# Low halves of four queries moved from GpSimd to VectorE, and two more heads in sixteen scored from split operands

## Chip, cores and metric

One NeuronCore of a Trainium2 chip runs the whole program in one launch. The metric is the device time of that launch in microseconds (us). Three runs of the kernel before gave 2055.65, 2057.89 and 2059.12 us, a median of 2057.89 us.

## What is computed

A two-layer block over x of shape 64 x 32 x 512 (64 sequences of 32 tokens, width 512), all in float32. The part that matters here is the attention of the first layer:

```
q, k, v = x @ Wq.T, x @ Wk.T, x @ Wv.T        # 32 query heads, 8 key/value heads, width 128
q, k    = rope(rmsnorm(q)), rope(rmsnorm(k))
kc, vc  = k_cache[block_table], v_cache[block_table]   # 16 pages of 32 keys for each sequence
scores  = q . [kc, k] / sqrt(128), masked by the sequence's length      # 544 keys
o       = softmax(scores) . [vc, v];  out = o @ Wo.T
```

It is followed by a folded product with a ternary matrix and, in the second layer, a LoRA mixture and a quantised feed-forward. Neither is touched.

## The kernel before

Three phases follow each other: the projections (to some 620 us), the attention (to some 1875 us) and the second layer. Only the attention changes.

**Units.** Attention works in units: one key/value head of one sequence, that is four query heads times 32 tokens (128 rows) against 544 keys. There are 512 units, 8 to a sequence; 16 units (two sequences) are a pair, 32 units a tile of `pipeline`. All engines run the same software pipeline (`pipeline` and `lagged`): each engine has a list of (stage, lag), and in step s each stage works on unit s - lag, in the order of the list. Below, "step n" is the step in which unit n's scores are masked (L992). Numbers of units are taken modulo 16 where nothing else is said. In step n:

- PE (`score`, L1140 and on) scores unit n, turns the probabilities of unit n - 3 (L1172) and weighs the values of unit n - 4 (L1191). Scores have a single pair of PSUM banks, so scoring unit n waits until unit n - 1 is masked (`wait(pe, masked, n)`). After unit 3 come 32 short products with the new values of the pair before; once in a tile, in step 7 of its first pair, the output projection L1218.
- DVE masks unit n, inverts the sums of unit n - 1, makes k_lo of unit n + 2 (L1011), and normalises unit n - 1 (L1003, L1004).
- ACT copies turned probabilities out of PSUM (L1086), exponentiates unit n (L1057), makes k_hi of unit n + 3 (L1068), and, where n is a multiple of 4, q_hi of the group of four units n + 4 to n + 7 (L1079).
- GpSimd, one step later, makes q_lo of this group (L954), and at every eighth unit gathers the values of a coming sequence with four indirect DMAs (L943, L945). In its list `low_queries` stands ahead of `load_values`.

**Whole and split units.** A whole unit is scored with two float32 products straight from q_seq and k_seq (L1162). A split unit is scored with six fp32r products of the parts k_hi, k_lo, q_hi, q_lo (L1158); its keys have to be cut by ACT (k_hi) and DVE (k_lo), its queries by ACT (q_hi) and GpSimd (q_lo), for the units of a group from its first split one to its last (`group_heads`). `WHOLE` names the whole units: 0, 6, 7, 8 and 9 of 16, so that 11 are split.

**Loads.** SP loads the keys of a sequence from `load_keys`: the queries (L877), the new keys (L879), the mask (L881) and 16 pages of 128 KB (L885). All but the queries count on one semaphore, 18 loads (`K_LOADS`). They go into the buffer of the sequence before last, once all its units are masked: that is at the end of mask 7 for a sequence that begins with unit 0, and of mask 15 for one that begins with unit 8. Who waits for all of these is, on ACT, `high_keys` of the sequence's first split unit:

```python
if not any(is_split(u) for u in range(unit // HK * HK, unit)):
    wait(act, k_loaded[par], loads_into(tile, unit) * 16 * K_LOADS)
```

`load_values` waits, in front of its gathers, for the units that last used the buffer: `wait(pool, pv_done, unit_count(tile, unit) - HK)`, that is until PE has weighed the values of unit 7 (or 15), which it does in step 11 (or 3).

Of the kernel before, what the change touches and what calls it, by code (L numbers as in the profile page):

```python
# [33 lines left out]
HQ, HK = 32, 8  # L34
# [663 lines left out]
def attention_phase(nc, io, keep, dram, w, raw):  # L698
    with ExitStack() as ctx:
# [14 lines left out]
        LAST = FIRST + KEYS  # L714
        SLOTS = 4
        SPLITS, KEYS_AHEAD, QUERIES_AHEAD = 2, 3, 4
        WHOLE = (0, 6, 7, 8, 9)
        PAIR = 2 * HK
        QUADS = PAIR // OG
        ident = keep["ident"]  # L720
# [204 lines left out]
        @block.gpsimd  # L925
        def _(pool):

            pool.iota(w["expert_i"][:, :], [[1, EXPERTS]], base=0, channel_multiplier=0).then_inc(experts_counted, 1)
            nc.gpsimd.tensor_copy(rows_now[:, 1, :], value_rows[:, CH:2 * CH]).then_inc(rows_set, 1)
            values = io["v_cache"].rearrange("a t h d -> (a t) (h d)")  # L930

            def load_values(tile, unit):
                if unit % HK:
                    return
                par = unit // HK % 2
                b = seq_of(tile, unit)

                at = unit // HK % BPT
                if first_sequence(tile, unit):
                    return  # L940
                wait(pool, pv_done, unit_count(tile, unit) - HK)
                pool.wait_ge(rows_set, b)
                nc.gpsimd.tensor_copy(rows_now[:, (at + 1) % BPT, :], value_rows[:, bass.ds((b + 1) * CH, CH)]).then_inc(rows_set, 1)  # L943
                for c in range(CH):
                    nc.gpsimd.indirect_dma_start(v_seq[par][:, c, :], None, values,  # L945
                                                 bass.IndirectOffsetOnAxis(rows_now[:, at, c:c + 1], 0)).then_inc(v_loaded[par], 16)

            def low_queries(tile, unit):
                if unit % OG:
                    return  # L950
                par, h, slot = unit // HK % 2, unit % HK, unit // OG % 2
                first, last = group_heads(unit)
                pool.wait_ge(q_hi_made, group_count(tile, unit) + 1)
                nc.gpsimd.tensor_tensor(q_lo[:, slot, first:last, :], q_seq[par][:, h + first:h + last, :],  # L954
                                        q_hi[:, slot, first:last, :].bitcast(F32), ALU.subtract).then_inc(q_lo_made, 1)

            pipeline(pool, TILES, UNITS, [(low_queries, HK - QUERIES_AHEAD), (load_values, HK // 2)])
            pool.wait_ge(f_hi_made, 1)
            nc.gpsimd.tensor_tensor(keep["folded_lo"][:, :, :], keep["folded"][:, 0:2, :], keep["folded_hi"][:, :, :].bitcast(F32), ALU.subtract)

        @block.vector
        def _(dve):
            def make_constants(tile, unit):
                if not isinstance(tile, int) or tile:
                    return
                shape = [P, TILES, EXPERTS]
                if unit == UNITS - 3:
                    nc.vector.memset(w["magic"][:, :], ROUND_MAGIC)
                    nc.vector.memset(w["minus_magic"][:, :], -ROUND_MAGIC)
                    dve.wait_ge(experts_counted, 1)  # L970
                    dve.wait_ge(lang_loaded, 16)
                    nc.vector.tensor_copy(w["expert"][:, :], w["expert_i"][:, :]).then_inc(constant_step, 1)
                    nc.vector.tensor_copy(w["lang"][:, :], w["lang_i"][:, :]).then_inc(constant_step, 1)
                if unit == UNITS - 2:
                    dve.wait_ge(constant_step, 2)
                    nc.vector.tensor_tensor(w["bias"][:, :, :], w["lang"][:, :].unsqueeze(2).broadcast_to(shape),
                                            w["expert"][:, :].unsqueeze(1).broadcast_to(shape), ALU.is_equal).then_inc(constant_step, 1)
                if unit == UNITS - 1:
                    dve.wait_ge(constant_step, 3)
                    nc.vector.tensor_scalar(w["bias"][:, :, :], w["bias"][:, :, :], LANG_BIAS, None, ALU.mult)  # L980

            def await_scores(tile, unit):

                par, n = unit // HK % 2, unit_count(tile, unit)
                if unit % HK == 0:
                    wait(dve, k_loaded[par], loads_into(tile, unit) * 16 * K_LOADS)
                dve.wait_ge(scores_done, n + 1)
                nc.vector.memset(tick[:, :], 0.0)

            def mask_and_max(tile, unit):  # L990
                par, s = unit // HK % 2, unit % SLOTS
                nc.vector.tensor_tensor_reduce(scored[:, unit % 2, :], scores[:, FIRST:LAST], mask[par][:, :],  # L992
                                               -SCALE, 3.0e38, ALU.add, ALU.min, top[:, s:s + 1]).then_inc(masked, 1)

            def invert(tile, unit):
                n, s = unit_count(tile, unit), unit % SLOTS
                dve.wait_ge(exped, n + 1)
                nc.vector.reciprocal(inverse[:, s:s + 1], total[:, s:s + 1]).then_inc(inverted, 1)

            def normalise(tile, unit):  # L1000
                n, s = unit_count(tile, unit), unit % SLOTS
                dve.wait_ge(inverted, n + 1)
                nc.vector.tensor_scalar(new_probs[:, unit // OG % 2, unit % OG, :], probs[:, s, CACHE:KEYS], inverse[:, s:s + 1], None, ALU.mult)  # L1003
                nc.vector.tensor_scalar(probs[:, s, 0:CACHE], probs[:, s, 0:CACHE], inverse[:, s:s + 1], None, ALU.mult).then_inc(normed, 1)  # L1004

            def low_keys(tile, unit):
                if not is_split(unit):
                    return
                par, h, slot = unit // HK % 2, unit % HK, split_slot(unit)
                dve.wait_ge(k_hi_made, split_count(tile, unit) + 1)  # L1010
                nc.vector.tensor_tensor(k_lo[:, slot, :].rearrange("p (j t) -> p j t", t=PSIZE), k_seq[par][:, :, h, :],  # L1011
                                        k_hi[:, slot, :].bitcast(F32).rearrange("p (j t) -> p j t", t=PSIZE), ALU.subtract).then_inc(k_lo_made, 1)

            def scale_weights(tile, unit):
                i = part_at(tile, unit, 0)
                if i is None:
                    return
                if i == 0:
                    nc.vector.tensor_copy(w["ffn"][:, :], keep["ffn_words"][:, :].bitcast(I8)).then_inc(ffn_made, 1)
                name, (which, k) = parts[i]  # L1020
                if name == "wide":
                    return
                part = part_of(raw[name], name, (which, k))
                scales = w["s_gate_up"][:, which, :].unsqueeze(1).broadcast_to([P, 2, INTER]) if name == "gate_up" else w["s_down"][:, :]
                dve.wait_ge(scales_loaded, 16 * 3)
                nc.vector.tensor_tensor(part, part, scales, ALU.mult).then_inc(w_scaled, 1)

            def low_weights(tile, unit):
                i = part_at(tile, unit, 2)
                if i is None:  # L1030
                    return
                name, at = parts[i]
                dve.wait_ge(w_hi_made, i + 1)
                nc.vector.tensor_tensor(part_of(w[f"{name}_lo"], name, at), part_of(raw[name], name, at),
                                        part_of(w[f"{name}_hi"], name, at).bitcast(F32), ALU.subtract).then_inc(w_lo_made, 1)

            def keep_last_outs(tile, unit):

                if not last_visit(tile, unit):
                    return  # L1040
                dve.wait_ge(pv_done, unit_count(tile, unit) + 1)
                for bank in range(OG // 2, OG):
                    for half in range(2):
                        dst, src = heads_of(bank, BPT - 2 + half, half)
                        ins = nc.vector.tensor_copy(dst, src)
                    ins.then_inc(outs_kept, 1)

            pipeline(dve, TILES, UNITS, [(await_scores, HK), (mask_and_max, HK), (invert, HK + 1), (low_keys, HK - 2), (normalise, HK + 1), (scale_weights, 0), (low_weights, 0), (make_constants, 0), (keep_last_outs, HK + 4)])

        @block.scalar  # L1050
        def _(act):
# [801 lines left out]
```

## Time and profile before

| | |
|---|---|
| median of three runs | 2057.89 us |
| the profiled execution's own time | 2060.57 us |
| its span, first to last instruction | 2058.7 us |
| granted TensorE clock, mean | 0.992 |
| busy: PE, DVE, ACT, GpSimd | 97%, 77%, 77%, 37% |
| attention: first to last of the 512 masks | 625.84 to 1869.84 us, 2.43 us each |

The span is the time of one profiled execution on the core; some 2 us lie around it. Busy time is summed over stages with different limits, so these shares say which engine is full, not what a stage waits for. Rows are lines of the trace: start, duration, engine, line, operation, output <- input. Releasers in brackets are inferred.

### The profile page before, as it was taken

To read this page: it belongs to the slowest core of one execution; us is meant where nothing else is said; L and a number is where in the kernel's file an instruction comes from. 1 tells how busy PE (TensorE), PEld (TensorE's weight loads), DVE (VectorE), ACT (ScalarE), POOL (GpSimd) and SP (SyncE) were. 2 spreads that over 40 slices of the span, in tenths; PEclk is the share of its full clock that TensorE was granted. 3 is DMA by queue.
4 is the path that set the end of the run, shared out by engine and by line. 5 is a ranking of instruction groups with operands and counts; after the bars stand their busy time and mean duration, and the time that the engine had idled before them with its cause. 6 is when DMAs were issued, how large, how long until landed. Compare 5 with 4: busy or idle time off the path is not lost. (4 is left out here: it accounts for less than half of the span.)

```text
span 2058.7 us, 51070 instructions
## 1 busy us (share of the span) xinstructions
PE 2004.1 (97%) x15056; PEld 1816.5 (88%) x15056; DVE 1593.6 (77%) x4871; ACT 1580.7 (77%) x3838; POOL 769.9 (37%) x955
## 2 busy tenths in 40 slices
PE   7999999999998999999999999999999999998998
PEld 6888888888887999999999999999999999998997
DVE  2678787777767877878878878878878878875997
ACT  4378888888877887888887887888888878875564
POOL 0067666666663333333332333332332332330000
PEclk9999999999998999999999999999999999999999
DMA  6644434433367877877977878888878888781111
GB/s 188 186 137 127 121 113 127 124 113 103 103 184 236 279 266 251 296 267 250 296 264 257 290 260 268 279 263 276 271 264 283 265 261 292 255 284 50 42 52 47
DMA packets 344560, 426.60 MB, mean 207 GB/s; under 512 B 31953, under 2 KB 279633, under 8 KB 344466
## 3 DMA queue, kind: packets, MB, share of 16 engines
q1 hardware_dynamic: 307072, 292.95, 45.6%
q0 software_dynamic: 36288, 132.14, 19.0%
q8 instruction: 44, 0.72, 0.1%
q10 hardware_dynamic: 1106, 0.38, 0.1%
q14 instruction: 50, 0.41, 0.1%
HBM read 370.68 MB, written 54.67 MB: 207 GB/s over the span
## 5 line engine op out<-in xcount | busy, mean ns | idle before, releaser
L992 DVE CUSTOM_DVE_ANT_0 scored<-scores,mask_rows 128x544 f32<-128x544 f32 x512 | 368.0, 719 | 228.7 <-issue 215.9
L1191 PE MATMUL outs<-probs_t,v_seq 128*128 128x128 f32 x4096 | 541.2, 275 | 1.0 <-DMA v_seq<-in_v_cache,rows_now 1.0
L1191 PEld LDWEIGHTS outs<-probs_t,v_seq 128*128 128x128 f32 x4096 | 497.9, 192 | 1.3 <-issue 1.2
L954 POOL TENSOR_TENSOR q_lo<-q_seq,q_hi 128x256 fp32r<-128x256 f32 (+2 forms) x128 | 142.4, 1113 | 763.5 <-ACT q_hi L1079 763.5
L1057 ACT ACTIVATE probs<-scored,top 128x544 f32<-128x544 f32 x512 | 383.3, 749 | 15.0 <-DVE top L992 12.3
L1086 ACT ACTIVATE probs_t<-cached_t 128x512 f32<-128x512 f32 x512 | 301.5, 589 | 67.2 <-PE cached_t L1172 65.9
L1172 PE MATMUL cached_t<-ident,probs 128*128 128x128 f32 x2048 | 308.6, 273 | 0.1
L945 POOL DMA_INDIRECT v_seq<-in_v_cache,rows_now x252 | 251.6, 998 | 69.2 <-issue 69.2
L1011 DVE TENSOR_TENSOR k_lo<-k_seq,k_hi 128x544 fp32r<-128x544 f32 x352 | 265.6, 755 | 5.8 <-ACT k_hi L1068 5.8
L1068 ACT ACTIVATE k_hi<-k_seq 128x544 fp32r<-128x544 f32 x352 | 229.5, 652 | 51.2 <-PE scores L1158 51.2
L665 POOL TENSOR_TENSOR roped<-straight,crossed 128x512 f32<-128x512 f32 x160 | 206.3, 1289 | 161.6 <-DVE straight L601 121.4
L1172 PEld LDWEIGHTS cached_t<-ident,probs 128*128 128x128 f32 x2048 | 241.7, 141 | 17.8 <-issue 2.8
L1158 PE MATMUL scores<-k_lo,q_hi 128*128 128x288 f32 x704 | 233.6, 332 | 21.6 <-DVE top L992 19.1
L1004 DVE TENSOR_SCALAR probs<-probs,inverse 128x512 f32<-128x512 f32 x512 | 245.9, 480 | 0.0
L348 PE MATMUL proj<-w_early,x_hi 128*128 128x512 f32 x768 | 216.7, 406 | 10.4 <-DVE w_early L570 9.3
L348 PE MATMUL proj<-w_pair,x_hi 128*128 128x512 f32 x768 | 212.7, 402 | 0.0
L444 ACT ACTIVATE roped<-roped,rstd 128x128 f32<-128x128 f32 x640 | 204.0, 397 | 5.1 <-DVE rstd L616 4.8
L1158 PE MATMUL scores<-k_hi,q_hi 128*128 128x288 f32 x704 | 203.8, 289 | 0.0
L1158 PE MATMUL scores<-k_hi,q_lo 128*128 128x288 f32 x704 | 202.9, 288 | 0.0
L1003 DVE TENSOR_SCALAR new_probs<-probs,inverse 128x32 f32<-128x32 f32 x512 | 186.7, 365 | 5.8
L1162 PE MATMUL scores<-k_seq,q_seq 128*128 128x256 f32 (+1 forms) x640 | 174.3, 395 | 1.9 <-PEq L114 1.6
L601 DVE TENSOR_TENSOR straight<-proj,tab 128x512 f32<-128x512 f32 x160 | 109.1, 682 | 84.8 <-POOL tab L653 42.0
(181 smaller groups left out, 3521.9 us busy)
## 6 DMA issues: line engine op xcount, KB each, us to landing
k_seq<-in_k_turned SPq DMA_DIRECT2D x1024, 128.0 KB, 4.2
q_kept<-x_in SPq DMA_DIRECT2D x128, 256.0 KB, 2.3
q_seq<-q_kept SPq DMA_DIRECT2D x64, 512.0 KB, 6.2
mask_rows<-mask_rows_kept SPq DMA_DIRECT2D x64, 272.0 KB, 7.0
v_seq<-in_w_turned SPq DMA_DIRECT2D x48, 256.0 KB, 3.7
v_kept<-x_in SPq DMA_DIRECT2D x128, 64.0 KB, 2.4
v_seq<-in_wo_turned SPq DMA_DIRECT2D x16, 512.0 KB, 4.1
k_kept<-x_in SPq DMA_DIRECT2D x32, 256.0 KB, 2.3
```

Source lines behind the costliest of these rows:

```text
L348: ins = nc.tensor.matmul(proj[u % BANKS][:, :], three[i][0][:, t, k, :], three[i][1][:, k, :], start=((i, k) == order[0]), stop=((i, k) == ...
L665: nc.gpsimd.tensor_tensor(roped[:, u % BANKS, :], straight[:, slot, :], crossed[:, slot, :], ALU.add).then_inc(rotated, 1)
L945: nc.gpsimd.indirect_dma_start(v_seq[par][:, c, :], None, values, bass.IndirectOffsetOnAxis(rows_now[:, at, c:c + 1], 0)).then_inc(v_loade ...
L992: nc.vector.tensor_tensor_reduce(scored[:, unit % 2, :], scores[:, FIRST:LAST], mask[par][:, :], -SCALE, 3.0e38, ALU.add, ALU.min, top[:, ...
L1004: nc.vector.tensor_scalar(probs[:, s, 0:CACHE], probs[:, s, 0:CACHE], inverse[:, s:s + 1], None, ALU.mult).then_inc(normed, 1)
L1011: nc.vector.tensor_tensor(k_lo[:, slot, :].rearrange("p (j t) -> p j t", t=PSIZE), k_seq[par][:, :, h, :], k_hi[:, slot, :].bitcast(F32).r ...
L1057: nc.scalar.activation(probs[:, s, :], scored[:, unit % 2, :], ACT.Exp, bias=top[:, s:s + 1], scale=-1.0, accum_out=total[:, s:s + 1]).the ...
L1068: nc.scalar.activation(k_hi[:, slot, :].rearrange("p (j t) -> p j t", t=PSIZE), k_seq[par][:, :, h, :], ACT.Copy).then_inc(k_hi_made, 1)
L1086: nc.scalar.activation(probs_t[:, unit % 2, 0:CH, :], cached_t[:, :, :], ACT.Copy).then_inc(cached_kept, 1)
L1158: ins = nc.tensor.matmul(scores[:, low:high], queries[a], ks[:, slot, low - FIRST:high - FIRST], start=(i == 0), stop=(i == 2))
L1172: ins = nc.tensor.transpose(cached_t[:, c, :], probs[:, s, c * P:(c + 1) * P], ident[:, :])
L1191: ins = nc.tensor.matmul(outs[:, i, quad * P:(quad + 1) * P], v_seq[par][:, c, h * D:(h + 1) * D], probs_t[:, unit % 2, c, :], start=(c == ...
```

## The change

The subtraction that makes q_lo moves from GpSimd's list to DVE's list. There it stands behind `normalise` with lag HK - QUERIES_AHEAD + 1, so in step n (n = 1, 5, 9, 13) DVE makes q_lo of the group n + 3 to n + 6 as the last thing. GpSimd keeps its value gathers alone, in the same step of its list. `WHOLE` becomes (6, 7, 8): units 0 and 9 are now split. By `group_heads` the q_lo and q_hi of the four groups of a pair are 512, 256, 384 and 512 columns wide (384, 256, 256 and 512 before).

```diff
-        WHOLE = (0, 6, 7, 8, 9)
+        WHOLE = (6, 7, 8)
...
@@ block.gpsimd
-            def low_queries(tile, unit):
-                if unit % OG:
-                    return
-                par, h, slot = unit // HK % 2, unit % HK, unit // OG % 2
-                first, last = group_heads(unit)
-                pool.wait_ge(q_hi_made, group_count(tile, unit) + 1)
-                nc.gpsimd.tensor_tensor(q_lo[:, slot, first:last, :], q_seq[par][:, h + first:h + last, :],
-                                        q_hi[:, slot, first:last, :].bitcast(F32), ALU.subtract).then_inc(q_lo_made, 1)
-
-            pipeline(pool, TILES, UNITS, [(low_queries, HK - QUERIES_AHEAD), (load_values, HK // 2)])
+            pipeline(pool, TILES, UNITS, [(load_values, HK // 2)])
...
@@ block.vector
+            def low_queries(tile, unit):
...
+                dve.wait_ge(q_hi_made, group_count(tile, unit) + 1)
+                nc.vector.tensor_tensor(q_lo[:, slot, first:last, :], q_seq[par][:, h + first:h + last, :],
+                                        q_hi[:, slot, first:last, :].bitcast(F32), ALU.subtract).then_inc(q_lo_made, 1)
...
-            pipeline(dve, TILES, UNITS, [(await_scores, HK), (mask_and_max, HK), (invert, HK + 1), (low_keys, HK - 2), (normalise, HK + 1), (scale_weights, 0), (low_weights, 0), (make_constants, 0), (keep_last_outs, HK + 4)])
+            pipeline(dve, TILES, UNITS, [(await_scores, HK), (mask_and_max, HK), (invert, HK + 1), (low_keys, HK - 2), (normalise, HK + 1), (low_queries, HK - QUERIES_AHEAD + 1), (scale_weights, 0), (low_weights, 0), (make_constants, 0), (keep_last_outs, HK + 4)])
```

## Rows read from the trace of the kernel before

**Rows 1.** Timeline of DVE (start, duration us): masks 13, 15, next pair's 12 to 15.

```profile
1284.23 0.72 DVE L992 CUSTOM_DVE_ANT_0 scored<-scores,mask_rows 128x544 f32<-128x544 f32 x1
...
1288.89 0.72 DVE L992 CUSTOM_DVE_ANT_0 scored<-scores,mask_rows 128x544 f32<-128x544 f32 x1 [0.53 <-issue]
...
1319.25 0.72 DVE L992 CUSTOM_DVE_ANT_0 scored<-scores,mask_rows 128x544 f32<-128x544 f32 x1
...
1321.32 0.72 DVE L992 CUSTOM_DVE_ANT_0 scored<-scores,mask_rows 128x544 f32<-128x544 f32 x1
...
1323.98 0.71 DVE L992 CUSTOM_DVE_ANT_0 scored<-scores,mask_rows 128x544 f32<-128x544 f32 x1
...
1325.81 0.72 DVE L992 CUSTOM_DVE_ANT_0 scored<-scores,mask_rows 128x544 f32<-128x544 f32 x1 [0.37 <-issue]
```

**Rows 2.** Timeline, step 12 of a pair: DVE, ACT and PE.

```profile
1319.97 0.71 DVE L1011 TENSOR_TENSOR k_lo<-k_seq,k_hi 128x544 fp32r<-128x544 f32 x1
...
1320.59 0.24 DVE L1003 TENSOR_SCALAR new_probs<-probs,inverse 128x32 f32<-128x32 f32 x1
...
1320.74 0.48 DVE L1004 TENSOR_SCALAR probs<-probs,inverse 128x512 f32<-128x512 f32 x1
...
1321.31 0.66 ACT L1068 ACTIVATE k_hi<-k_seq 128x544 fp32r<-128x544 f32 x1 [0.17 <-PE scores L1158]
...
1321.55 1.06 PE L1191 MATMUL outs<-probs_t,v_seq 128*128 128x128 f32 x8
```

**Rows 3.** Timeline of a step in which PE waits for the mask.

```profile
1200.31 0.71 DVE L992 CUSTOM_DVE_ANT_0 scored<-scores,mask_rows 128x544 f32<-128x544 f32 x1
...
1201.27 0.37 PE L1158 MATMUL scores<-k_lo,q_hi 128*128 128x288 f32 x1 [0.41 <-DVE top L992]
...
1202.30 0.72 DVE L992 CUSTOM_DVE_ANT_0 scored<-scores,mask_rows 128x544 f32<-128x544 f32 x1
```

**Rows 4.** Timeline of DVE: masks of units 1, 3, 6, 7, 9, 11 of a pair.

```profile
1293.23 0.72 DVE L992 CUSTOM_DVE_ANT_0 scored<-scores,mask_rows 128x544 f32<-128x544 f32 x1
...
1297.62 0.72 DVE L992 CUSTOM_DVE_ANT_0 scored<-scores,mask_rows 128x544 f32<-128x544 f32 x1
...
1305.32 0.72 DVE L992 CUSTOM_DVE_ANT_0 scored<-scores,mask_rows 128x544 f32<-128x544 f32 x1 [0.41 <-issue]
...
1307.68 0.72 DVE L992 CUSTOM_DVE_ANT_0 scored<-scores,mask_rows 128x544 f32<-128x544 f32 x1 [0.89 <-issue]
...
1312.18 0.72 DVE L992 CUSTOM_DVE_ANT_0 scored<-scores,mask_rows 128x544 f32<-128x544 f32 x1 [0.28 <-issue]
...
1317.17 0.72 DVE L992 CUSTOM_DVE_ANT_0 scored<-scores,mask_rows 128x544 f32<-128x544 f32 x1
```

**Rows 5.** Timeline of step 13: q_lo on GpSimd and DVE beside it.

```profile
1322.46 1.16 POOL L954 TENSOR_TENSOR q_lo<-q_seq,q_hi 128x384 fp32r<-128x384 f32 x1 [8.34 <-ACT q_hi L1079]
...
1322.66 0.99 DVE L1003 TENSOR_SCALAR new_probs<-probs,inverse 128x32 f32<-128x32 f32 x1
```

**Rows 6.** Groups of instructions by line and shape, whole span (busy us, mean ns).

```profile
L954 POOL TENSOR_TENSOR q_lo<-q_seq,q_hi 128x512 fp32r<-128x512 f32 x32 | 50.6, 1582 | 165.5 <-ACT q_hi L1079 165.5
...
L582 DVE TENSOR_TENSOR x_lo<-roped,x_hi 128x512 fp32r<-128x512 f32 x16 | 11.1, 692 | 37.5 <-ACT x_hi L397 37.5
```

**Rows 7.** Timeline: first value gather of the pair, and k_hi that waits for keys.

```profile
1323.91 1.00 POOL L945 DMA_INDIRECT v_seq<-in_v_cache,rows_now  x1 [0.16 <-issue]
...
1325.48 0.65 ACT L1068 ACTIVATE k_hi<-k_seq 128x544 fp32r<-128x544 f32 x1
```

**Rows 8.** Timeline of SP, the pages of keys behind mask 7.

```profile
1311.48 8.66 SPq L885 DMA_DIRECT2D k_seq<-in_k_turned  x16
```

**Rows 9.** k_seq by tile, 1319.7 to 1320.0 us: the last page's way to landing.

```profile
DMA to landing us min/median/max: 3.9/3.9/3.9
```

**Rows 10.** DMA queues, 1335 to 1336 us: packets, MB, share of 16 engines.

```profile
q0 software_dynamic: 78, 0.29, 71.1%
q1 hardware_dynamic: 103, 0.10, 30.5%
```

More of the change, by code:

```diff
@@ L1012, in low_keys @@
                                         k_hi[:, slot, :].bitcast(F32).rearrange("p (j t) -> p j t", t=PSIZE), ALU.subtract).then_inc(k_lo_made, 1)
+            def low_queries(tile, unit):
+                if unit % OG:
+                    return
+                par, h, slot = unit // HK % 2, unit % HK, unit // OG % 2
+                first, last = group_heads(unit)
+                dve.wait_ge(q_hi_made, group_count(tile, unit) + 1)
+                nc.vector.tensor_tensor(q_lo[:, slot, first:last, :], q_seq[par][:, h + first:h + last, :],
+                                        q_hi[:, slot, first:last, :].bitcast(F32), ALU.subtract).then_inc(q_lo_made, 1)
             def scale_weights(tile, unit):
```

## The prediction

> **What bounds the kernel now.** I read the page's busy shares first, then the groups of instructions, then the timeline of one pair of sequences, step by step, and last SP's and GpSimd's queues with the DMA traffic. PE is 97% busy, and in the attention it is nearly alone on the path, but only just. A step between two split units takes 2.07 us from mask to mask (1319.25 to 1321.32) [rows 1]. DVE's own work in it is almost as long: the next instruction starts 0.72 after the mask with k_lo, at 1320.59 with new_probs and at 1320.74 with probs [rows 2]; from probs to the next mask takes 0.40 where nothing is waited for. That makes 0.72 + 0.62 + 0.15 + 0.40 = 1.89. The loop through the single score buffer is nearly as long too: 0.96 from a mask's start to the start of scoring where PE stands waiting (1200.31 to 1201.27), and 1.03 from there to the next mask (1202.30) [rows 3], some 2.00. PE itself needs 1.04 from mask to scoring (2.07 less 1.03). So DVE may be 0.08 late before PE stands, and 0.19 in the steps 2, 6, 10 and 14, where PE turns the new probabilities as well: such a step takes 2.36 where a whole unit's plain one takes 2.25 (1305.32 to 1307.68; two steps from there to 1312.18 take 4.50) [rows 4], 0.11 more.
>
> While GpSimd subtracts, DVE stands: q_lo of 384 columns runs from 1322.46 for 1.16 us, and beside it new_probs takes 0.99 in place of 0.24 [rows 2, 5]. Four of these a pair make DVE late.
>
> **Part 1: q_lo leaves GpSimd.** Without lateness steps 1+2, 9+10 and 13+14 would take 2.07 + 2.18 = 4.25 each. They take 4.39 (1293.23 to 1297.62), 4.99 (1312.18 to 1317.17) [rows 4] and 4.49 or 4.66 (1321.32 to 1325.81; 1284.23 to 1288.89) [rows 1]. Steps 5+6 score whole units and lose nothing. That is 0.14 + 0.74 + 0.33 = 1.21 us a pair. The 512-column form alone takes GpSimd 1.58 [rows 6].
>
> In their place DVE gets a subtraction of its own at the end of the steps 1, 5, 9 and 13. The nearest row is x_lo, the same operation and kinds on 512 columns: 0.69 [rows 6], of which 0.08 overlaps with the next, as with k_lo (0.71, next 0.62 later) [rows 2]: 0.61. In proportion to the columns, with some 0.07 fixed, 384 columns cost 0.47 and 256 cost 0.34. Steps 9 and 13 become 1.89 + 0.61 = 2.50, DVE is 0.43 late, and PE loses 0.43 - 0.19 = 0.24 in each. Step 1 becomes 2.23: 0.16 late, within the 0.19. Step 5 makes no k_lo (unit 7 is whole) and has room. Left are 0.48 a pair, so the part saves 0.73. Bounds: nothing lost at all (1.21 saved), and, if the subtraction were to cost the whole 0.69 and each step with it nothing were hidden, 3 x 0.43 lost (nothing saved). I take 0.73, since the slack is measured.
>
> **Part 2: units 0 and 9 split.** Each takes a whole step's 2.25 to a split step's 2.07: 0.18, twice a pair, 0.36 [rows 1, 4]. DVE gets k_lo (0.62) in steps 7 and 14, ACT k_hi in steps 6 and 13, q_hi 128 columns more in steps 4 and 12. Step 7 is a whole step or the long one with the projection; DVE fits with 1.89 in 2.25. Step 14 follows the late 13 and takes at most the loop's 2.00, above 1.89. ACT: in step 12 k_hi already starts at the end of the scoring it waits for (idle 0.17) [rows 2]; a step with k_hi and q_hi runs late by about the 0.43 by which DVE is late too, so the two hide each other. The cover is DVE's lateness; without it ACT would cost 0.1 to 0.3 in steps 9 and 13.
>
> Together 0.73 + 0.36 = 1.09 a pair, 32 pairs: **35 us saved**, if nothing new is waited for.
>
> **Part 3: what is moved past what.** Two waits are shifted towards each other. (a) The first split unit of a sequence is where ACT waits for all keys. For unit 0 this was k_hi of unit 1, at 1325.48 [rows 7], 17.8 after mask 7 (1307.68). Now it is k_hi of unit 0, one step earlier, in steps that are shorter themselves. From mask 7 on: mask 9 at 2.25 + 2.07 = 4.32, mask 11 at 4.32 + 4.25 + 0.24 = 8.81, mask 13 at 12.95, mask 14 at 15.45. ACT would come to this k_hi at 15.4. (b) The keys: SP issues the last of the 16 pages 0.33 before 1320.14, at 12.1 [rows 8]; it lands 3.9 later, at 16.0 [rows 9], of which some 0.5 is the backlog behind the gathers that now run into the burst's start: 15.5 without it. (c) GpSimd's gathers come later than they could, since low_queries stands ahead of them: the first is issued at 1323.91, 2.6 after mask 13 [rows 1, 7]. What remains for them to wait for is the weighing of unit 7, in step 11, which ends 1.3 after the mask (1321.55 + 1.06 against 1321.32, in the same place of a step) [rows 1, 2]. With 0.4 for the copy of rows and the wake the first gather is issued at 8.81 + 1.7 = 10.5. So the gathers move two and a half steps forward, out of the next burst's start and into this burst's tail.
>
> While both queues have work, the pages move at 0.10 MB in a us and the gathers at 0.29 [rows 10]. Data flow some 2.3 us after an issue (part of the 3.9), so the gathers' from 12.8 on, when the four last pages, 0.52 MB, are still to come. At 0.10 this takes 5.2 us, and a landing 0.4 more: 18.4; a slow first gather may give back 0.2: **18.2**. Then k_hi starts at 18.3, not 15.4, k_lo 0.73 later at 19.0, and the normalising and mask 15 stand behind it on DVE: 19.0 + 0.62 + 0.15 + 0.40 = 20.2, where 15.45 + 2.00 = 17.45 would do. Behind ACT's wait stand the copy of unit 11's turned probabilities and exponentials of unit 14; PE ends up waiting for mask 15. That costs 2.75 us, and hardly any comes back. It strikes where step 7 has no projection: the second pair of each tile but the last, 15 times. With it (3.8 us more between masks 7 and 14) the keys are there. In the other half pairs the first k_hi, unit 9's, is in step 6, over 2 us after what I get for the landing by the same sum. 15 x 2.75 = **41 us lost**. Bounds: landing at 15.5 costs 0.1 a time, 2 us in all; at 19.9 (below) 67 us.
>
> The Trainium skill, "DMA: Bandwidth & Descriptors", section "Queues, rings and completion order", says that each DMA engine goes round its queues and drains a whole packet of one before it turns to the next. Strictly that would make one page alternate with one gather; the traced mix of 103 to 78 transfers lies between that and free sharing.
>
> **The sum.** -35 + 41 = +6 on the profiled execution's 2060.57 us, of 2058.7 span: 2066.6. The median shown is 2.7 lower, so the same sum gives 2064 there, which I predict. A measurement of this kernel can tell about 0.2%, 4 us, from no change. The forecast is a near balance of two large terms, the second being the softer: each 0.5 us of landing is 7.5 us.
>
> **Rivals.**
> 1. *The keys are in time.* The gathers start later than I think, or the tail is hardly slowed; the landing is at 15.5. For it: all four pages would fit if the gathers' data began 2 us later. Against: nothing but the weighing of unit 7 holds the gathers. Then -35 + 2: 2025 us, faster. It decides from a landing below 17.8.
> 2. *One gather for each page.* Four pages behind four gathers, 0.52 + 2.1 MB at the 0.39 MB of both queues, is 6.7 us: landed at 19.9, mask 15 at 21.9, 4.5 lost, 67 in all: 2090 us, slower. For it: a page needs its slowest of 16 engines. Against: the mix above.
> 3. *ACT or DVE becomes the bound elsewhere.* DVE has 0.18 of slack in a split step, ACT 0.17, and 13 of 16 now use it. Should each split step lose 0.05 more, 32 x 13 x 0.05 = 21: 2085 with the forecast's stall.
> 4. *The change does not free DVE*, since its own q_lo costs what GpSimd's did: part 1 gives nothing, 23 us more: 2087, or 2048 with the keys in time.
>
> **How the numbers follow.** Forecast (a stall of 1.9 to 3.6 us, 2051 to 2077, its own range) 0.64; rival 1 0.20; rival 2 0.07; rivals 3 and 4 0.09 together. The range 2026 to 2080 leaves out most of rivals 2 to 4 and half of rival 1 (0.1 + 0.1). Faster: rival 1, a fifth of the forecast and a little of the rest, 0.35. Same: a quarter of the forecast, 0.18. Slower: the rest, 0.47.
>
> **What would show it.** Right: k_lo of unit 0 in step 14 of every second pair has idle time before it of 2 to 3 us, ended by ACT's k_hi, and k_hi's by DMA k_seq; the first gather is issued under 2 us after mask 11; steps 9+10 take 4.5, steps 15 and 8 take 2.07; no DVE row beside GpSimd is stretched. Wrong: step 14 as short in these pairs as in the others (rival 1), or over 6 us (rival 2); steps 2.1 to 2.2 everywhere (rival 3).

## The result

The kernel after takes 2043.96 us (median of four runs, 2041.76 to 2046.28); the kernel before, on the same chip, 2057.68. The ratio is 0.9933, 95% interval 0.9920 to 0.9945: 0.7% faster, 14 us. The forecast was 2064, no faster.

The page of the kernel after: busy time by engine, and the shares of two groups.

```profile
PE 1992.2 (97%) x15184; PEld 1819.2 (89%) x15184; DVE 1616.9 (79%) x5063; ACT 1608.3 (79%) x3902; POOL 653.1 (32%) x827
...
L1068 ACT ACTIVATE k_hi<-k_seq 128x544 fp32r<-128x544 f32 x416 | 273.5, 658 | 69.8 <-PE scores L1158 54.2
...
L1002 DVE TENSOR_TENSOR k_lo<-k_seq,k_hi 128x544 fp32r<-128x544 f32 x416 | 294.9, 709 | 14.7 <-ACT k_hi L1068 14.6
```

DVE and ACT have more work than before (77% of the span each) and the time is still shorter.

From the first to the last of the 512 masks the kernel before takes 1244.00 us, the kernel after 1229.55. The timeline of one second pair of a tile, masks 7, 9, 11, 12, 13, 14, 15 (as [rows 4] and [rows 1]; start, duration us):

```profile
1376.49 0.72 DVE L983 CUSTOM_DVE_ANT_0 scored<-scores,mask_rows 128x544 f32<-128x544 f32 x1 [0.89 <-issue]
...
1380.82 0.72 DVE L983 CUSTOM_DVE_ANT_0 scored<-scores,mask_rows 128x544 f32<-128x544 f32 x1
...
1385.33 0.72 DVE L983 CUSTOM_DVE_ANT_0 scored<-scores,mask_rows 128x544 f32<-128x544 f32 x1
...
1387.40 0.72 DVE L983 CUSTOM_DVE_ANT_0 scored<-scores,mask_rows 128x544 f32<-128x544 f32 x1
1389.47 0.72 DVE L983 CUSTOM_DVE_ANT_0 scored<-scores,mask_rows 128x544 f32<-128x544 f32 x1
1391.97 0.72 DVE L983 CUSTOM_DVE_ANT_0 scored<-scores,mask_rows 128x544 f32<-128x544 f32 x1
1396.45 0.72 DVE L983 CUSTOM_DVE_ANT_0 scored<-scores,mask_rows 128x544 f32<-128x544 f32 x1
```

Steps 7+8 take 4.33 (a split unit's step in place of a whole one's), 9+10 take 4.51 where they took 4.99, step 13 takes 2.50, and step 14 takes 4.48. That last number is the stall, and here it is at its largest. The same stretch, the rows that make it (timeline of ACT and DVE):

```profile
1394.57 0.66 ACT L1068 ACTIVATE k_hi<-k_seq 128x544 fp32r<-128x544 f32 x1 [2.72 <-DMA k_seq<-in_k_turned]
...
1395.26 0.73 DVE L1002 TENSOR_TENSOR k_lo<-k_seq,k_hi 128x544 fp32r<-128x544 f32 x1 [2.49 <-ACT k_hi L1068]
```

ACT waits for the keys, DVE for ACT, and the mask stands behind k_lo. The list of waits in the attention (us in total, times, the longest) has the sum:

```profile
ACT k_hi L1068 <- DMA k_seq<-in_k_turned: 14.9, 9, 2.7
DVE k_lo L1002 <- ACT k_hi L1068: 14.6, 10, 2.5
```

ACT's tenth wait, of 1.93 us, ended within 0.02 us of the end of a scoring on PE, and the trace puts it down to that. The stall comes only in second pairs of a tile, but not in all of them. In the second pair of the next tile, step 14 loses nothing (masks 13, 14, 15):

```profile
1469.00 0.72 DVE L983 CUSTOM_DVE_ANT_0 scored<-scores,mask_rows 128x544 f32<-128x544 f32 x1
1471.50 0.72 DVE L983 CUSTOM_DVE_ANT_0 scored<-scores,mask_rows 128x544 f32<-128x544 f32 x1
1473.39 0.72 DVE L983 CUSTOM_DVE_ANT_0 scored<-scores,mask_rows 128x544 f32<-128x544 f32 x1
```

Of the 15 second pairs that can stall, 10 have a step 14 of 2.62 to 4.48 us and 5 have 1.89 or 1.90. What sets the two kinds apart is GpSimd's first gather. First the stalled pair (0.15 us after its mask 12 at 1387.40), then the one without a stall (0.83 after its mask 12 at 1466.93), timeline of GpSimd:

```profile
1386.87 0.47 POOL L943 COPY rows_now<-value_rows 128x4 uint32 x1 [12.04 <-PE outs L1191]
1387.55 0.96 POOL L945 DMA_INDIRECT v_seq<-in_v_cache,rows_now  x1 [0.21 <-issue]
```

```profile
1466.40 0.47 POOL L943 COPY rows_now<-value_rows 128x4 uint32 x1 [12.03 <-PE outs L1191]
1467.76 1.43 POOL L945 DMA_INDIRECT v_seq<-in_v_cache,rows_now  x1 [0.89 <-issue]
```

The copy waits for PE's weighing (L1191), as predicted. In every third tile GpSimd loses 0.7 us more between copy and gather ("issue": nothing that the profile shows), and these are exactly the tiles without a stall. DMA queues in the stalled pair, 1388 to 1389.5 and 1389.5 to 1391 us:

```profile
q1 hardware_dynamic: 451, 0.41, 87.7%
```

```profile
q0 software_dynamic: 79, 0.32, 76.6%
q1 hardware_dynamic: 77, 0.07, 19.7%
```

Ahead of the gathers SP's queue moves 0.41 MB in 1.5 us; once their data flow it moves 0.07, about 0.05 MB in a us.

What SP's queue still has to move when the gathers' data begin can be counted, as each page of keys is 128 transfers of 1 KB. Behind the last page the queue holds one more load of 128, new values (v_new, L895), issued some 0.5 us later. First the stalled pair from 1389.5 to 1395 us, then the one without a stall from 1469.9 to 1473 (of the 262 packets 226 have 1 KB, of the 51 there are 42; the others have 4 bytes each):

```profile
q1 hardware_dynamic: 262, 0.23, 14.1%
```

```profile
q1 hardware_dynamic: 51, 0.04, 4.1%
```

In the ten stalled pairs 207 to 263 transfers of 1 KB are left at the first data of a gather: that is v_new's 128 and most or all of the last page. In the five others 38 to 71 are left: fewer than v_new has. The trace does not name a transfer's load; as v_new's was issued last and k_hi waits for nothing in these pairs, I take them to be its own.

### The profile page after: what moved, and what is told of

It is laid out like the page before. It is cut to its first block and busy times, and to the rows that moved or that the text cites. A ratio compares the mean times of both kernels' runs of the same rounds, so it can differ in the third digit from the quotient of the medians.

```text
span 2043.5 us, 51608 instructions
## 1 busy us (share of the span) xinstructions
PE 1992.2 (97%) x15184; PEld 1819.2 (89%) x15184; DVE 1616.9 (79%) x5063; ACT 1608.3 (79%) x3902; POOL 653.1 (32%) x827
## 5 line engine op out<-in xcount | busy, mean ns | idle before, releaser
L1191 PE MATMUL outs<-probs_t,v_seq 128*128 128x128 f32 x4096 | 542.4, 276 | 0.0
L1191 PEld LDWEIGHTS outs<-probs_t,v_seq 128*128 128x128 f32 x4096 | 499.0, 192 | 0.1
L1068 ACT ACTIVATE k_hi<-k_seq 128x544 fp32r<-128x544 f32 x416 | 273.5, 658 | 69.8 <-PE scores L1158 54.2
L1002 DVE TENSOR_TENSOR k_lo<-k_seq,k_hi 128x544 fp32r<-128x544 f32 x416 | 294.9, 709 | 14.7 <-ACT k_hi L1068 14.6
L945 POOL DMA_INDIRECT v_seq<-in_v_cache,rows_now x252 | 269.9, 1071 | 90.6 <-issue 90.5
L1158 PE MATMUL scores<-k_lo,q_hi 128*128 128x288 f32 x832 | 276.9, 333 | 11.6 <-DVE top L983 5.3
L943 POOL COPY rows_now<-value_rows 128x4 uint32 (+1 forms) x63 | 15.9, 252 | 838.2 <-PE outs L1191 445.1
L995 DVE TENSOR_SCALAR probs<-probs,inverse 128x512 f32<-128x512 f32 x512 | 252.2, 492 | 0.0
L1158 PE MATMUL scores<-k_hi,q_hi 128*128 128x288 f32 x832 | 241.1, 290 | 0.0
L1158 PE MATMUL scores<-k_hi,q_lo 128*128 128x288 f32 x832 | 240.3, 289 | 0.0
L1158 PEld LDWEIGHTS scores<-k_lo,q_hi 128*128 128x128 f32 x832 | 158.9, 191 | 26.8 <-DVE top L983 8.1
L348 PEld LDWEIGHTS proj<-w_early,x_hi 128*128 128x128 f32 x768 | 139.1, 190 | 39.6 <-DVE x_lo L582 11.4
```

What stands on the lines that cost most here:

```text
L348: ins = nc.tensor.matmul(proj[u % BANKS][:, :], three[i][0][:, t, k, :], three[i][1][:, k, :], start=((i, k) == order[0]), stop=((i, k) == ...
L1068: nc.scalar.activation(k_hi[:, slot, :].rearrange("p (j t) -> p j t", t=PSIZE), k_seq[par][:, :, h, :], ACT.Copy).then_inc(k_hi_made, 1)
L1158: ins = nc.tensor.matmul(scores[:, low:high], queries[a], ks[:, slot, low - FIRST:high - FIRST], start=(i == 0), stop=(i == 2))
L1191: ins = nc.tensor.matmul(outs[:, i, quad * P:(quad + 1) * P], v_seq[par][:, c, h * D:(h + 1) * D], probs_t[:, unit % 2, c, :], start=(c == ...
```

## Experiments

All times are medians; each ratio is to the kernel before on the same chip, which took 2059.16 us beside the first four experiments and 2059.42 beside the others. A tile is 32 steps. Each diff is against the kernel after, that of the second experiment against the kernel before.

### q_lo on DVE, whole units as before

```diff
-        WHOLE = (6, 7, 8)
+        WHOLE = (0, 6, 7, 8, 9)
```

> q_lo on DVE, but units 0, 6, 7, 8, 9 whole as before. My theory: each pair loses 0.24 us behind q_lo in steps 9 and (less, as only 384 columns) 13, and the first k_hi of a sequence that begins with unit 0 is unit 1's again, 1.5 us later, so that the keys are in time although the gathers come early. Part 1 alone saves 0.73 to 0.85 us a pair, 23 to 27 us: 2031 to 2035 us, no wait of k_hi for k_seq. Rival: the early gathers alone make the keys late and the wait stays, some 17 us: 2047 to 2052 us.

Measured: 2029.26 us, ratio 0.9864 (0.9849 to 0.9879), some 15 us below the kernel after and 2 us below the band of the theory. k_hi waits for k_seq twice, for 0.34 and 0.36 us, and step 14 stays at 1.9 in both pairs. A tile takes 76.1 us (77.77 before; 75.7 in four of the five tiles of the kernel after without a stall). Masks 9 and 10 of a second pair, and q_lo between them:

```profile
1371.92 0.72 DVE L983 CUSTOM_DVE_ANT_0 scored<-scores,mask_rows 128x544 f32<-128x544 f32 x1 [0.28 <-issue]
...
1373.81 0.68 DVE L1011 TENSOR_TENSOR q_lo<-q_seq,q_hi 128x512 fp32r<-128x512 f32 x1
...
1374.42 0.72 DVE L983 CUSTOM_DVE_ANT_0 scored<-scores,mask_rows 128x544 f32<-128x544 f32 x1
```

q_lo starts 1.89 after the mask and the next mask 0.61 later: both terms of part 1 as predicted. Between first and last mask 27.6 us go, 0.86 a pair; part 1 had 0.73, with 512 columns in step 13 where this kernel has 384 (step 13 takes 2.36). The move of q_lo is worth all of the gain. The early gathers alone do no harm, and the rival falls, but only just: the two waits show pages that landed at 17.5 after mask 7, where unit 1's k_hi wants them at 17.2 and unit 0's would have wanted them at 15.3. So the keys can be late here too; what has moved is the need.

### Two more units split, q_lo left on GpSimd

```diff
-        WHOLE = (0, 6, 7, 8, 9)
+        WHOLE = (6, 7, 8)
```

> q_lo stays on GpSimd, only 6, 7, 8 are whole. Steps 15 and 8 take 2.07 in place of 2.25: 0.36 us a pair, 11.5 us saved. But q_lo of group 0 grows from 384 to 512 columns, so step 13 costs as much as step 9 does now (0.74 in place of 0.33 lost a pair): 13 us lost. My theory: 2055 to 2062 us, no change, with no wait for k_seq, as low_queries holds the gathers back. Rival: the two more split units make the keys late by themselves (k_hi of unit 0 comes one step earlier): 10 us or more above that, with k_hi waiting for DMA k_seq in step 13.

Measured: 2064.82 us, ratio 1.0030 (1.0019 to 1.0041), 0.3% slower, 3 us above my theory's band. What the theory had left out is a stall of the same kind. Timeline of ACT in a second pair, and the list of waits:

```profile
1404.62 0.66 ACT L1068 ACTIVATE k_hi<-k_seq 128x544 fp32r<-128x544 f32 x1 [1.10 <-DMA k_seq<-in_k_turned]
```

```profile
ACT k_hi L1068 <- DMA k_seq<-in_k_turned: 13.5, 15, 1.5
```

Here the gathers come late, at the start of SP's burst, and push the pages back: the last page lands 16.2 to 17.3 us after mask 7 (15.0 to 16.0 in the kernel before, the first tile apart). k_hi of unit 0 could start at 15.8, so it waits in each of the 15 second pairs, though mostly for less than 1.2 us, of which DVE's lateness hides part. So both the earlier need and the gathers' place count. Split alone, units 0 and 9 are a loss.

### The gathers one unit later

```diff
-                wait(pool, pv_done, unit_count(tile, unit) - HK)
+                wait(pool, pv_done, unit_count(tile, unit) - HK + 1)
```

> The kernel after, but GpSimd's gathers wait for one unit more to be weighed (pv_done one higher), 2.07 us later. My theory: the last page of keys has landed when the gathers' data begin to flow, so k_hi of unit 0 no longer waits and step 14 takes 1.9 to 2.0 in every pair: the 16 to 17 us of stalls go, 2026 to 2029 us. Rival: the keys are late for another reason (SP's issue, ACT's own lateness): step 14 keeps its 0.8 to 2.6 us of extra in two of three tiles, 2042 to 2046 us.

Measured: 2030.12 us, ratio 0.9858 (0.9843 to 0.9873), 1 us above the band. No wait for k_seq is left in the attention, and step 14 takes 1.9 in all 15 second pairs. When the gathers' data begin, 14.8 us after mask 7 or later, at most 2 of SP's transfers are left. First to last mask takes 1211.86, 17.7 less than the kernel after; 15.6 of it are the ten long steps 14. The stall and its cause are shown, and its price: 17.7 us in the profiled executions (the two ratios, 0.9933 and 0.9858, are 15 us apart).

The medians put this kernel level with q_lo alone (2029.26). In the attention it is 4.5 us shorter (1211.86 against 1216.37), but in the two profiled executions its projections took 3.9 us longer and its second layer 3.0 us, with the same code. So units 0 and 9 split are worth some 4.5 us at best, and the medians do not show it.

### The keys one unit later

```diff
-                wait(sp, masked, unit_count(tile, unit) - HK)
+                wait(sp, masked, unit_count(tile, unit) - HK + 1)
```

> The kernel after, but SP starts each load of keys one unit later (masked one higher), 2.25 us behind mask 8 in place of mask 7 (2.07 behind mask 0 for the other sequences). My theory: the path from the last page to k_hi of unit 0 has no slack in the second pairs of a tile, so 15 times 2.3 us or more come on top, more since more pages then share with the gathers: 2080 to 2105 us; in first pairs, with the projection, nothing. Rival: there are 2 us of slack and the stall comes from the gathers taking the place of something else: 2044 us.

Measured: 2264.75 us, ratio 1.0995 (1.0978 to 1.1012). There is no slack, but the sum was far off: I had overlooked that a unit later is 6 us later in first pairs, behind the projection (step 7), so that these stall too; and a second pair loses 3.7 to 7.6 us in step 14, not 2.3 more than before. I put that down to more pages that meet the gathers; no run separates it from the delay itself. The wait in the list, to 1890 us (196.0 us and 45 times over the whole run):

```profile
ACT k_hi L1068 <- DMA k_seq<-in_k_turned: 172.9, 40, 7.9
```

### The gathers half a microsecond later

```diff
                 wait(pool, pv_done, unit_count(tile, unit) - HK)
+                wait(pool, scores_done, unit_count(tile, unit) - 3)
```

> The kernel after, but GpSimd waits ahead of its gathers for unit 12's (or 4's) scores as well, so that the first gather is issued some 0.5 us later: 0.6 to 0.8 us behind mask 12 in place of 0.15. In the trace of the kernel after, the five second pairs without a stall are those whose first gather came at mask 12 + 0.83. My theory: the keys' tail misses the gathers by a few tenths of a us, so that this small delay clears all stalls: 2029 to 2033 us, step 14 at 1.9 in all second pairs. Rival: contention is spread over the whole tail in proportion, as the prediction had it (0.1 MB in a us): then half a us takes off half a us in each of 10 pairs, 5 us: 2038 to 2040 us.

Measured: 2029.66 us, ratio 0.9853 (0.9838 to 0.9868), the same as with the gathers a whole unit later. Mask 12 of a second pair, and GpSimd's first gather in it:

```profile
1379.33 0.72 DVE L984 CUSTOM_DVE_ANT_0 scored<-scores,mask_rows 128x544 f32<-128x544 f32 x1
```

```profile
1380.23 1.36 POOL L946 DMA_INDIRECT v_seq<-in_v_cache,rows_now  x1 [0.50 <-issue]
```

The gather comes at mask 12 + 0.90 in place of + 0.15, and all stalls go (first to last mask 1211.62). A cost that grows by the delay alone is excluded, as the rival's 2038 to 2040 us did not come: 0.75 us of delay took off up to 2.6 us of stall. In this kernel 0 to 110 of SP's 1 KB transfers are left when the gathers' data begin, never as many as v_new's 128, against 207 to 263 in the stalled pairs. That fits an outcome which turns on whether the last page is through. Places between + 0.17 and + 0.80 were not tried, and why the same place costs 0.7 us in one pair and 2.6 in another stays open.

### q_lo in two halves

Gathers one unit later, and low_queries split for the two 512-column groups:

```diff
-(low_queries, HK - QUERIES_AHEAD + 1), (scale_weights, 0)
+(low_queries(0), HK - QUERIES_AHEAD + 1), (low_queries(1), HK - QUERIES_AHEAD + 2), (scale_weights, 0)
```

> Gathers one unit later (as the third experiment), and q_lo of the two 512-column groups made in two halves, at the end of the steps 9 and 10, and 13 and 14. Theory: DVE is then 0.16 late at mask 10, within the slack of 0.19, and 0.2 late at mask 11, of which 0.08 is slack: 0.12 to 0.14 lost in place of 0.24, twice a pair, 32 pairs: 6 to 8 us less than the third experiment's 2030, 2022 to 2024 us. Rival: what counts is DVE's total work, which grows by the fixed part of a second instruction: 2030 to 2034 us.

Measured: 2025.27 us, ratio 0.9837 (0.9823 to 0.9850), the fastest median of the study, 1.6% below the kernel before, and 1 us above the theory's band. Its interval overlaps with that of the kernel with undivided q_lo and late gathers, and first to last mask only 1.6 us go (1210.28). Masks 9, 10, 11, 12 and the halves:

```profile
1371.97 0.72 DVE L983 CUSTOM_DVE_ANT_0 scored<-scores,mask_rows 128x544 f32<-128x544 f32 x1
...
1373.86 0.42 DVE L1017 TENSOR_TENSOR q_lo<-q_seq,q_hi 128x256 fp32r<-128x256 f32 x1
1374.20 0.72 DVE L983 CUSTOM_DVE_ANT_0 scored<-scores,mask_rows 128x544 f32<-128x544 f32 x1
...
1376.13 0.42 DVE L1017 TENSOR_TENSOR q_lo<-q_seq,q_hi 128x256 fp32r<-128x256 f32 x1
1376.47 0.72 DVE L983 CUSTOM_DVE_ANT_0 scored<-scores,mask_rows 128x544 f32<-128x544 f32 x1
...
1378.46 0.72 DVE L983 CUSTOM_DVE_ANT_0 scored<-scores,mask_rows 128x544 f32<-128x544 f32 x1
```

2.23 + 2.27 + 1.99 is 6.49, where 2.49 + 2.00 + 2.08 is 6.57: 0.08 a time against my 0.12. In first pairs the steps 13 to 15 gain the same, but in second pairs they take 6.62 where they took 6.50: there the halves cost 0.12. Of the 5.3 us between the two profiled executions 3.0 lie behind the last mask, where the code is the same, so most of the 5 us of the medians is not this edit's gain.

### Whole units where q_lo is made

Gathers one unit later, and in turn:

```diff
-        WHOLE = (6, 7, 8)
+        WHOLE = (7, 8, 11, 15)
```

> Gathers one unit later, and the whole units put where q_lo is made: 7, 8, 11 and 15, so that steps 5, 9 and 13 have no k_lo. Against the third experiment (6, 7, 8 whole): one whole unit more costs 0.18, step 9 and 13 lose nothing in place of 0.24 each, step 1 makes 384 columns in place of 256 and loses 0.1: 0.2 saved a pair, 6 us: 2024 us. Rival: unit 6 split gives ACT k_hi and the copies of four heads in the same steps 3 to 6, and ACT becomes late by 0.4 to 0.8 a pair: 2036 to 2050 us.

```diff
-        WHOLE = (6, 7, 8)
+        WHOLE = (6, 7, 8, 11, 15)
```

> The same with unit 6 whole too: 0.18 a pair dearer on PE by the theory, but step 1 makes 256 columns and loses nothing: 0.12 a pair saved against the third experiment, 4 us: 2026 us, ACT undisturbed. Rival: a whole unit costs more than 0.18, or the steps around have no slack: 2030 us or more.

Measured: 2029.38 us, ratio 0.9854 (0.9839 to 0.9869), and 2027.38, ratio 0.9842 (0.9829 to 0.9856), where 2024 and 2026 were expected; neither can be told from 2030.12. In the second kernel, masks 9 to 11 and q_lo:

```profile
1370.41 0.72 DVE L983 CUSTOM_DVE_ANT_0 scored<-scores,mask_rows 128x544 f32<-128x544 f32 x1
...
1371.80 0.55 DVE L1011 TENSOR_TENSOR q_lo<-q_seq,q_hi 128x384 fp32r<-128x384 f32 x1
...
1372.50 0.72 DVE L983 CUSTOM_DVE_ANT_0 scored<-scores,mask_rows 128x544 f32<-128x544 f32 x1
...
1374.86 0.72 DVE L983 CUSTOM_DVE_ANT_0 scored<-scores,mask_rows 128x544 f32<-128x544 f32 x1 [0.39 <-issue]
```

Step 9 loses nothing (2.09), step 10 scores the whole unit in 2.36: 4.45 against 4.50. With three, four or five whole units a tile takes 75.65 to 75.7 us each: where PE and DVE are this close, 0.18 of PE and 0.24 behind DVE can be traded for each other, at no profit. In the kernel with unit 6 split, step 4 grows from 2.07 to 2.23 and step 5 falls from 2.25 to 2.00, half of what was expected; the rival's 0.4 to 0.8 did not come.

## Why the prediction was wrong

1. **Part 1 and part 2 were right, nearly step by step.** Steps 1, 9 and 13 became 2.23, 2.50 and 2.50, 9+10 together 4.51 against 4.25 + 0.24; the steps with units 0 and 9 became 2.07 to 2.09, and 2.12 once a tile. A tile without a stall is 75.7 us against 77.77: 1.03 a pair, where 1.09 stood. The first tile gained nothing in the kernel with late gathers (78.60, 78.64 before); why is open, as other runs had 76.6 to 78.7. The 35 us were 32.
2. **The new wait was the predicted one**, in place, order and releasers: k_hi of unit 0 for the last page, k_lo behind it, mask 15 behind that, in second pairs only.
3. **Its size was wrong: 41 us forecast, 17.7 measured.** This is the step that failed, and with it the sign. The term that was mis-sized is "the four last pages, 0.52 MB, are still to come" when the gathers' data begin. The meeting itself was placed well, if by two misses that cancel: the first gather is issued 11.06 or more after mask 7 (1376.49 to 1387.55), not 10.5, but its data begin 1.7 to 2.0 us later, not 2.3: at 12.8 to 13.1, where 12.8 stood. What SP still had to move then was 207 to 263 transfers in place of some 500 of the pages alone, and 128 of them are v_new's, which the sum left out: about one page of keys. I had placed the end of the pages' data at 15.1, from a landing at 15.5 that was read off a burst with backlog. Unhindered, in the kernel with late gathers, the last page is issued at 11.5 to 11.8, not 12.1, and by count the pages' last transfer starts at some 13.3 to 13.8.
4. **The rate was wrong the other way.** I took 0.10 MB in a us from a window in which both queues had long been full. From the meeting to its last transfer SP's queue got 0.045 to 0.066 MB in a us in the stalled pairs. The Trainium skill, "DMA: Bandwidth & Descriptors", section "Queues, rings and completion order", has each engine drain a whole packet of one queue before it turns to the next; I had given that rule a chance of 0.07 as a rival, on account of that window's mix. Of the 77 packets of SP's queue that stand beside 79 of the gathers, 64 have 1 KB: 48 of them beside 13 in the first 0.5 us, 16 beside 66 in the next us. In the window of [rows 10] it was 89 beside 71. These mixes follow no one ratio, so the trace neither bears the rule out nor refutes it, and why SP's tail gets so little stays open.
5. **The price was not linear, and not in every pair.** I priced the landing at 7.5 us for each 0.5 us, in 15 pairs. The runs show that the first gather at mask 12 + 0.80 or later costs nothing, and at + 0.15 to + 0.17 it costs 0.7 to 2.6 us, 1.6 on average, in 10 pairs. Rival 1 (keys in time, 2025 us) is what a third of the pairs did, and what the whole kernel does with half a us of delay on GpSimd, at 2029.66. It had 0.20.

The measured 2043.96 lies inside the range, between rival 1 and the forecast, and the longest stall, 2.6 us, comes near the forecast's 2.75. Both are in part luck, as two errors work against each other there: a fourth of the pages, at half of the rate. The chance of faster, 0.35, was too low, as the stall's spread was drawn around a size with far too much still to come.

## What to carry to other kernels

A helper engine that is relieved of work starts its other work earlier: ask what its next instruction waits for, when it will now run, and what else uses that resource then. Here a change worth 29 us (2059.16 to 2030.12) gave half of it back, because gathers that nothing held any more ran into the tail of a burst with a reader at its end; a wait of half a us on an idle engine brought it back. And when such a meeting decides, count what is really left to move at that moment, with every load of the queue, and take a transfer's way from where nothing else runs, not from a burst with backlog. If the reader's last load is through, the meeting is free; if not, little data can cost a lot.

## What the hardware showed that was not expected

- GpSimd's first gather comes 0.7 us later in every third tile (0.89 in place of 0.21 between copy and gather, then 1.43 in place of 0.96 for the gather), in fixed rhythm through the whole attention. The profile names no releaser; the cause stays open.
- A copy of 4 columns on GpSimd takes 0.47 us after a wait of 12 us, and 0.18 in the kernel before, close behind other work.
- 64 transfers of 1 KB in 1.5 us beside a gather, against 403 just before: SP's tail gets about half of what it gets in the middle of a long overlap (0.10 MB in a us [rows 10]).
- Beside q_lo on GpSimd new_probs took a median of 0.73 us on DVE in the kernel before, 107 times, against 0.24 elsewhere; in the kernel after its mean over all 512 is 0.24.
